# A gate's biased copy ahead of its tanh on ScalarE, and GpSimd waiting for the copy alone

## The chip, the cores and the metric

The kernel runs on one core of a Trainium2 chip. A core has five engines that run their own instruction lists side by side and meet at semaphores: TensorE (PE, matmuls into PSUM; its weight loads are shown as PEld), VectorE (DVE), ScalarE (ACT), GpSimd (POOL) and SyncE (SP, which issues the DMAs). Each engine takes its instructions strictly in the order of its list; an instruction that waits holds up all behind it. PSUM has eight banks of 128x512 float32 here, and GpSimd works on SBUF. The metric is the device time of one execution in microseconds (us); the median of several runs counts.

## What is computed

The input is 8 sequences of 256 tokens with 128 features. Two layers of the form `x = x + attention(xn) * silu(ffn(xn))` follow each other, with `xn` the layer norm of `x`. The change lies in the second layer's feed-forward part, a mixture of 32 routed experts (8 chosen per token) and a shared one:

```
gate = silu(einsum('th,ehi->eti', x, Wg) + bg[:, None, :])
up = einsum('th,ehi->eti', x, Wu) + bu[:, None, :]
down = einsum('eti,eih->eth', gate * up, Wd) + bd[:, None, :]
routed = einsum('te,eth->th', w_full, down)
return shared + routed
```

`w_full` holds the token's weight for each expert, zero for those not chosen. All experts are computed for all tokens.

## The kernel before

The 2048 tokens are worked through in 4 chunks of 512. For every chunk there is a first layer, the second layer's attention (in `max`, `score`, `values`, `back`, `norm` and `turn` steps) and the second layer's experts. The 32 experts are taken as 16 pairs of 64 inner features, so that a pair fills 128 partitions; the shared expert is a 17th, half-filled one. A step `gate/n`, `up/n` or `down/n` belongs to chunk n // 17 and pair n % 17.

One list of steps, `PROGRAM`, written out by hand, sets the order on all engines: each engine walks through it and picks what concerns it. `gate` stands for TensorE's gate matmul (L799), two ScalarE instructions and one GpSimd product; `up` for TensorE's second matmul (L806) and the two VectorE instructions of the function `expert`; `down` for the third matmul (L818). The list mixes these with the attention steps of the same or the next chunk, and gives each step its PSUM bank.

For pair n the work goes like this. TensorE puts the gate matmul into a bank. ScalarE reads the bank twice: first `gt` = tanh(half of the biased gate) (L1038), then `gb` = the biased gate itself (L1041). GpSimd multiplies `gb` in place by the tokens' weights `wb` of the pair's two experts (L1152); a DMA has brought `wb` from a scratch tensor in DRAM. VectorE makes h = (gt + 1) * gb (L1328), which is twice the weighted silu (the weights carry the half), and then h = (up + bu) * h (L1335), from the bank of the `up` matmul. TensorE's `down` matmul adds `wd` times h to one accumulating bank. `gt` and `gb` have two buffers each, `h1` three.

The semaphores around it: `s_gate_act` rises by one at each of ScalarE's two instructions, so it is at 2n + 1 when the first of pair n is done and at 2n + 2 when both are. GpSimd's product waits for 2n + 2 and for the weights; VectorE's L1328 waits for 2n + 2 and for the product (`s_ga_done`); the next user of the gate's bank waits for 2n + 2. ScalarE begins gate n when TensorE has finished its matmul and VectorE the second instruction of pair n - 2.

Other work on GpSimd: the masking of the exponentials (`affine_select`, L1145), some additions and subtractions (L1135, L1139), and the power in the norms (`pow`; L1156 after each half chunk of attention, L1113 and L1126 in the layer norms). VectorE also takes the maxima of the scores (L1352), turns and normalises the attention's output (L1371 to L1377), and makes the new `x1` of a chunk in the step `back0` (L1278, L1280, L1282); `minus` begins with the smaller of two tiles of negated maxima (L1359) and ends with what TensorE's L867 reads.

Of the kernel before, what the change touches and what calls it, by code (L numbers as in the profile page):

```python
# [8 lines left out]
ACT = mybir.ActivationFunctionType  # L9
# [167 lines left out]
def build(nc, t):  # L177

    with ExitStack() as ctx:
        def sb(name, shape, dt=F32):  # L180
            return ctx.enter_context(nc.sbuf_tensor(name, shape, dt))

        def sem(name):
            return ctx.enter_context(nc.semaphore(name))
# [40 lines left out]
        bgh = sb("bgh", [P, PAIRS + 1])  # L225
# [58 lines left out]
        gt = sb("gt", [P, 2, CHUNK])  # L284
# [126 lines left out]
        s_gate_act = sem("gate_act")  # L411
# [39 lines left out]
        def at(i, name, k):  # L451

            return i * PER[name] + k
# [5 lines left out]
        def side(c):  # L459

            return int(c == 1)

        def held(step):

            return BANK["out0", step[1]] if step[0] == "back0" else BANK.get(step, 0)

        def one_bank(step):

            return psum[:, BANK[step], :]

        def two_banks(step):

            return psum[:, BANK[step]:BANK[step] + 2, :]
# [5 lines left out]
        def group(c, b, g):  # L479

            return (c * CB + b) * GROUPS + g

        def unit(c, b, g, u):

            return 3 * group(c, b, g) + u
# [425 lines left out]
        def _(act):  # L911
            A = nc.scalar.activation
# [108 lines left out]
            for step in PROGRAM:  # L1021
                kind, c, *rest = step
                if kind in FRONT:
                    front(kind, c, held(step))
                elif kind == "setup":

                    act.wait_ge(s_lam_exp, 1)
                    A(lam_e[:, :, :], lam_e[:, :, :], ACT.Exp).then_inc(s_setup_act, 1)
                    act.wait_ge(s_setup_vec, N_SETUP_VEC)
                    act.wait_ge(s_weights_in, wall)  # L1030
                elif kind == "gate":
                    j = c % STEPS
                    rows = INNER if j == PAIRS else P
                    act.wait_ge(s_gate_ps, c + 1)
                    if c >= 2:

                        act.wait_ge(s_h_done, c - 1)
                    A(gt[0:rows, c % 2, :], one_bank(step)[0:rows, :], ACT.Tanh, bias=bgh[0:rows, j:j + 1], scale=0.5).then_inc(s_gate_act, 1)  # L1038

                    half, bias = (0.5, bgh) if j == PAIRS else (1.0, bg)  # L1040
                    A(gb[0:rows, c % 2, :], one_bank(step)[0:rows, :], ACT.Identity, bias=bias[0:rows, j:j + 1], scale=half).then_inc(s_gate_act, 1)  # L1041
                elif kind == "minus":
                    b = rest[0]
                    act.wait_ge(s_mrow_ps, at(c, "mrow_ps", b + 1))
                    A(mrows[:, b * SEQ:(b + 1) * SEQ], one_bank(step)[0:3 * HC, 0:SEQ], ACT.Copy).then_inc(s_mrow_sb, 1)
                elif kind == "score":
                    b, g, u = rest
                    n = group(c, b, g)
                    if n == 0 and u == 0:
                        act.wait_ge(s_var1, at(1, "var1", 1))  # L1050
                    if n >= 2 and u == 0:

                        act.wait_ge(s_pv_ps, n - 1)
                    act.wait_ge(s_sc_ps, 3 * n + u + 1)
                    dst, cols = (pk0[g % 2][:, 4 * u:4 * u + 4, :], SEQ) if u < 2 else (pk1[g % 2], P)
                    A(dst.rearrange("p (h m) q -> p m h q", m=2),  # L1056
                      two_banks(step).rearrange("p m (h q) -> p m h q", q=cols), ACT.Exp, scale=SCALE1).then_inc(s_pk_done, 1)
                elif kind == "norm":
                    b = rest[0]
                    act.wait_ge(s_oc_done, group(c, b, GROUPS))  # L1060
                    A(osq[:, :, :], oc[:, 2 * b:2 * b + 2, :], ACT.Square).then_inc(s_osq, 1)
                elif kind == "end":
                    act.wait_ge(s_acc_ps, (c + 1) * STEPS)
                    if c:
                        act.wait_ge(s_fg_done, c)
                    A(fth[:, :], psum[:, ACC, :], ACT.Tanh, bias=bdsh[:, :], scale=0.5).then_inc(s_fth_done, 1)
# [3 lines left out]
        def _(pool):  # L1070
# [38 lines left out]
            for step in PROGRAM:  # L1109
                kind, c, *rest = step  # L1110
                if kind == "norm0":
                    pool.wait_ge(s_var0, at(c, "var0", 1))
                    pw(rstd_of[side(c)][:, :], vare_of[side(c)][:, :], minus_half[:, 0:TILES], ALU.pow).then_inc(s_power, 1)  # L1113
                    pool.wait_ge(s_power, powers[0])
                    powers[0] += 1
                    pw(shift_of[side(c)][:, :], less_of[side(c)][:, :], rstd_of[side(c)][:, :], ALU.mult).then_inc(s_rstd0, 1)
                    if c == 0:
                        masks()

                        pool.wait_ge(s_xn0, TILES)  # L1120
                        pool.memset(v1[:, :, :, :], 0.0).then_inc(s_rooms, 1)
                        pool.wait_ge(s_rooms, 1)
                        pool.memset(v1[:, :, :, DV:DV + 1], 1.0).then_inc(s_rooms, 1)
                elif kind == "norm1":
                    pool.wait_ge(s_var1, at(c, "var1", 1))
                    pw(rstd_of[side(c)][:, :], vare_of[side(c)][:, :], minus_half[:, 0:TILES], ALU.pow).then_inc(s_power, 1)  # L1126
                    pool.wait_ge(s_power, powers[0])
                    powers[0] += 1
                    pw(shift_of[side(c)][:, :], less_of[side(c)][:, :], rstd_of[side(c)][:, :], ALU.mult).then_inc(s_rstd1, 1)
                elif kind in ("hidden0", "hidden1"):  # L1130
                    for n in range(2):
                        f = 2 * int(kind[6:]) + n
                        pool.wait_ge(s_ha_done[c % 2], at(c // 2, "ha_done", f + 1))
                        pool.wait_ge(s_hb_done[c % 2], at(c // 2, "hb_done", f + 1))
                        pw(ha_of[side(c)][:, f, :], ha_of[side(c)][:, f, :], hb_of[side(c)][:, f % 2, :], ALU.add).then_inc(s_hsum_done[c % 2], 1)  # L1135
                elif kind in ("queries1", "keys1"):
                    for n in ((0, 1) if kind == "queries1" else (2, 3)):
                        pool.wait_ge(s_part2, at(c, "part2", n + 1))
                        pw(parts[:, 2, n, :], qkf[:, n, :], parts[:, 1, n, :], ALU.subtract).then_inc(s_part3, 1)  # L1139
                elif kind == "score":  # L1140

                    b, g, u = rest
                    dst, heads = (pk0[g % 2][:, 4 * u:4 * u + 4, 0:P], 4) if u < 2 else (pk1[g % 2], GHC)
                    pool.wait_ge(s_pk_done, unit(c, b, g, u) + 1)
                    pool.affine_select(out=dst, in_=dst, compare_op=ALU.is_ge, fill=0.0, base=0,  # L1145
                                       pattern=[[0, heads], [1, P]], channel_multiplier=-1).then_inc(s_pk_masked, 1)
                elif kind == "gate" and c % STEPS < PAIRS:
                    j = c % STEPS
                    k = (c // STEPS * PAIRS + j) // 2
                    pool.wait_ge(s_gate_act, 2 * c + 2)  # L1150
                    pool.wait_ge(s_wb_in[k % 2], 32 * (k // 2 + 1))
                    pw(gb[:, c % 2, :], gb[:, c % 2, :], wb[:, k % 2, j % 2, :], ALU.mult).then_inc(s_ga_done, 1)  # L1152
                elif kind == "norm":
                    b = rest[0]
                    pool.wait_ge(s_ms_done, at(c, "ms_done", b + 1))
                    pw(orms[:, b, :, :], oms[:, b, :, :], minus_half[:, :].rearrange("p (a b) -> p a b", a=2), ALU.pow).then_inc(s_orms_done, 1)  # L1156
# [315 lines left out]
```

## Time and profile before

| what | value |
|---|---|
| timed runs | 476.57, 477.0 and 478.2 us, median 477.0 |
| span of the profiled execution, first to last instruction | 475.8 us |
| TensorE busy | 447.1 us, 94% |
| VectorE busy | 382.6 us, 80% |
| ScalarE busy | 280.1 us, 59% |
| GpSimd busy | 264.6 us, 56% |

The profiled execution has no time of its own beside its span; the median of the runs lies 1.2 us above that span. The profile gives each instruction's start and length, for idle time ahead of an instruction what ended it, and the chain of work that ended last: 70% of that chain is TensorE's, 17% VectorE's, 3% GpSimd's and 2% ScalarE's. Idle time of an engine costs nothing as long as nobody waits for that engine. TensorE's instructions overlap and their ends are modelled, so its busy share is not a share of its peak.

### The profile page before, as it was taken

What the parts mean: (1) busy time and instruction counts of PE and PEld (TensorE: products, weight loads), DVE (VectorE), ACT (ScalarE), POOL (GpSimd) and SP (SyncE); (2) the same over time, 40 slices, a digit from 0 to 9 for tenths busy, and PEclk for the clock granted to TensorE, in tenths of its full rate; (3) what the DMA queues carried; (4) which work ended last, traced back from release to release, by engine and by line L of the source; (5) the groups of instructions that cost most, each with busy time, mean ns of one, the idle gap of its engine ahead of it and who ended that gap; (6) DMA issues with size and microseconds to landing.
All of it is one profiled execution on the core that took longest, in us unless ns stands there. A gap on an engine that the chain in (4) does not pass through costs nothing.

```text
span 475.8 us, 8534 instructions
## 1 busy us (share of the span) xinstructions
PE 447.1 (94%) x3046; PEld 219.7 (46%) x3046; DVE 382.6 (80%) x814; ACT 280.1 (59%) x456; POOL 264.6 (56%) x236
## 2 busy tenths in 40 slices
PE   7898797799999999999979999999999999999995
PEld 5555345454444445454434544464434354434331
DVE  2545349988998898888978996879889999976894
ACT  3655465357657735738866544457784656567641
POOL 6140451136646675717854476626778467557982
PEclk9999799799999999999989999999999999999999
DMA  7910179847961810313677491014792653122100
GB/s 266 365 28 1 36 243 147 168 62 220 227 131 47 159 20 10 90 46 92 189 182 123 110 157 50 1 45 127 244 187 47 131 97 94 45 69 69 46 23 22
DMA packets 54952, 52.54 MB, mean 110 GB/s; under 512 B 5086, under 2 KB 44542, under 8 KB 54270
## 3 DMA queue, kind: packets, MB, share of 16 engines
q1 hardware_dynamic: 54910, 52.00, 45.8%
q8 instruction: 24, 0.39, 0.4%
q14 instruction: 18, 0.15, 0.1%
HBM read 37.47 MB, written 13.89 MB: 108 GB/s over the span
## 4 chain that ended last, share of the span: by engine, by line
PE 70%; DVE 17%; issue 4%; POOL 3%; ACT 2%; DMA 2%; POOLq 1%; SPq 1%; DVEq 0%; ACTq 0%
PE banks L799 10%; PE banks L806 9%; PE banks L818 8%; PE banks L837 8%; PE banks L889 6%; PE banks L738 3%; PE banks L729 3%; PE banks L753 3%; PE banks L732 3%; DVE nmax L1352 3%; PE banks L831 3%; PE banks L777 3%; PE banks L894 3%; DMA oc<-in_x 2%; DVE h L1328 2%
## 5 line engine op out<-in xcount | busy, mean ns | idle before, releaser
L1152 POOL TENSOR_TENSOR gb<-gb,wb 128x512 f32<-128x512 f32 x64 | 85.2, 1336 | 77.7 <-ACT gb L1041 70.0
L1056 ACT ACTIVATE pk<-banks 128x1024 f32<-128x1024 f32 x96 | 94.6, 1024 | 32.8 <-PE banks L837 31.2
L1145 POOL TENSOR_SCALAR_AFFINE_SELECT pk<-pk 128x512 f32<-128x512 f32 (+1 forms) x96 | 80.5, 851 | 39.0 <-ACT pk L1056 38.9
L1038 ACT ACTIVATE gt<-banks,bgh 128x512 f32<-128x512 f32 (+1 forms) x68 | 46.7, 686 | 76.2 <-PE banks L799 57.4
L1352 DVE TENSOR_REDUCE nmax<-banks 128x8 f32<-128x1024 f32 x64 | 76.1, 1216 | 5.8 <-PE banks L837 5.7
L799 PE MATMUL banks<-xnt,wg 128*128 128x512 f32 x128 | 67.8, 622 | 0.0
L806 PE MATMUL banks<-xnt,wu 128*128 128x512 f32 x128 | 65.7, 609 | 0.9 <-DVE out_tok L1410 0.7
L818 PE MATMUL banks<-h,wd 128*128 128x512 f32 x128 | 65.5, 610 | 0.8 <-DVE h L1335 0.8
L1335 DVE SCALAR_TENSOR_TENSOR h<-banks,bu,h 128x512 f32<-128x512 f32 x64 | 48.1, 751 | 12.3 <-PE banks L806 10.4
L1328 DVE SCALAR_TENSOR_TENSOR h<-gt,gb 128x512 f32<-128x512 f32 x64 | 50.7, 793 | 2.9 <-POOL gb L1152 2.8
L1156 POOL TENSOR_TENSOR orms<-oms,minus_half 128x32 f32<-128x32 f32 x8 | 43.9, 5483 | 10.3 <-DVE oms L1385 10.3
L1041 ACT ACTIVATE gb<-banks,bg 128x512 f32<-128x512 f32 x64 | 43.7, 683 | 0.0
L1352 DVE TENSOR_REDUCE nmaxf<-banks 128x8 f32<-128x1024 f32 x32 | 38.9, 1217 | 1.4 <-PE banks L837 1.3
L837 PE MATMUL banks<-ka,qa 50*128 50x128 bf16 x768 | 37.4, 220 | 2.6 <-DVE nmax L1352 2.3
L837 PE MATMUL banks<-qa,ka 53*128 53x128 bf16 (+1 forms) x512 | 32.5, 246 | 3.5 <-DVE hb L1249 2.6
L806 PEld LDWEIGHTS banks<-xnt,wu 128*128 128x128 f32 x128 | 22.9, 192 | 27.5 <-issue 19.1
L889 PE MATMUL banks<-pk,v 128*32 128x512 f32 x256 | 34.9, 618 | 0.5 <-POOL pk L1145 0.2
L837 PEld LDWEIGHTS banks<-ka,qa 50*128 50x128 bf16 x768 | 28.1, 96 | 14.5 <-issue 5.4
L837 PEld LDWEIGHTS banks<-qa,ka 53*128 53x128 bf16 x512 | 16.9, 94 | 35.1 <-issue 17.3
L818 PEld LDWEIGHTS banks<-h,wd 128*128 128x128 f32 x128 | 22.3, 189 | 22.4 <-issue 18.9
L799 PEld LDWEIGHTS banks<-xnt,wg 128*128 128x128 f32 x128 | 22.0, 191 | 20.2 <-issue 14.5
L1371 DVE STREAM_TRANSPOSE banks<-banks 128x512 f32<-128x512 f32 x32 | 23.1, 722 | 8.4 <-PE banks L894 8.4
(261 smaller groups left out, 678.0 us busy)
## 6 DMA issues: line engine op xcount, KB each, us to landing
wb<-wt_scratch SPq DMA_DIRECT2D x64, 256.0 KB, 4.1
parts_scratch<-parts SPq DMA_DIRECT2D x16, 384.0 KB, 3.1
qa<-parts_scratch SPq DMA_DIRECT2D x32, 192.0 KB, 5.4
ka<-parts_scratch SPq DMA_DIRECT2D x32, 192.0 KB, 6.5
parts_scratch<-parts SPq DMA_DIRECT2D x16, 256.0 KB, 3.3
parts_scratch<-parts SPq DMA_DIRECT2D x16, 128.0 KB, 2.7
ha<-in_wkq SPq DMA_DIRECT2D x1, 1024.0 KB, 4.9
wb<-in_wvo SPq DMA_DIRECT2D x1, 1024.0 KB, 7.6
```

Of the source, the lines that this page charges most:

```text
L799: m = mm(one_bank(("gate", n)), wg[:, j * P:(j + 1) * P], xnt1[:, c % 2, :], start=True, stop=True)
L806: mm(one_bank(("up", n)), wu[:, j * P:(j + 1) * P], xnt1[:, c % 2, :], start=True, stop=True).then_inc(s_up_ps, 1)
L818: m = mm(psum[:, ACC, :], wd[:, j, :], h1[:, n % HR, :], start=(j == 0), stop=False)
L837: last = mm(s[m][:, h, :], stat[half, b, h0 + h, row:row + P], move[half, b, h0 + h, tile0:tile0 + width], start=(h == 0 and not masked), ...
L889: mm(o[32 * hh:32 * hh + 32, :, :], v1[:, 2 * b, head, :], pk0[g % 2][:, 2 * hh:2 * hh + 2, :], start=True, stop=False, skip_group_check=True)
L1038: A(gt[0:rows, c % 2, :], one_bank(step)[0:rows, :], ACT.Tanh, bias=bgh[0:rows, j:j + 1], scale=0.5).then_inc(s_gate_act, 1)
L1056: A(dst.rearrange("p (h m) q -> p m h q", m=2), two_banks(step).rearrange("p m (h q) -> p m h q", q=cols), ACT.Exp, scale=SCALE1).then_inc ...
L1145: pool.affine_select(out=dst, in_=dst, compare_op=ALU.is_ge, fill=0.0, base=0, pattern=[[0, heads], [1, P]], channel_multiplier=-1).then_i ...
L1152: pw(gb[:, c % 2, :], gb[:, c % 2, :], wb[:, k % 2, j % 2, :], ALU.mult).then_inc(s_ga_done, 1)
L1328: link(V.scalar_tensor_tensor(out=h, in0=gt[0:rows, n % 2, :], scalar=1.0, in1=gb[0:rows, n % 2, :], op0=ALU.add, op1=ALU.mult))
L1335: V.scalar_tensor_tensor(out=h, in0=up, scalar=bu[0:rows, j:j + 1], in1=h, op0=ALU.add, op1=ALU.mult).then_inc(s_h_done, 1)
L1352: V.tensor_reduce(dst, src, AX, ALU.max, negate=True).then_inc(s_nmax_done, 1)
```

## The change

ScalarE's two instructions change places, and GpSimd's product waits for one of them in place of both. VectorE and TensorE wait as before for both. The list of steps, the banks and the buffers are unchanged.

```diff
                     if c >= 2:
 
                         act.wait_ge(s_h_done, c - 1)
-                    A(gt[0:rows, c % 2, :], one_bank(step)[0:rows, :], ACT.Tanh, bias=bgh[0:rows, j:j + 1], scale=0.5).then_inc(s_gate_act, 1)
-
                     half, bias = (0.5, bgh) if j == PAIRS else (1.0, bg)
                     A(gb[0:rows, c % 2, :], one_bank(step)[0:rows, :], ACT.Identity, bias=bias[0:rows, j:j + 1], scale=half).then_inc(s_gate_act, 1)
+                    A(gt[0:rows, c % 2, :], one_bank(step)[0:rows, :], ACT.Tanh, bias=bgh[0:rows, j:j + 1], scale=0.5).then_inc(s_gate_act, 1)
                 elif kind == "minus":
...
                     k = (c // STEPS * PAIRS + j) // 2
-                    pool.wait_ge(s_gate_act, 2 * c + 2)
+                    pool.wait_ge(s_gate_act, 2 * c + 1)
                     pool.wait_ge(s_wb_in[k % 2], 32 * (k // 2 + 1))
```

Only ScalarE's rows change places. Besides `gt` and `gb`, the names in them are: `banks` PSUM, `bg` and `bgh` the gate's bias and half of it, `hb` and `xn` tiles of the first layer's last steps, `pk` the exponentials of the scores, `tmp` the second norm's output with its `shift` and `rstd`, `osq` the squares for the attention's norm, `v` the attention's values, `mrows` the negated maxima.

ScalarE between the third chunk's first layer and its second norm (about 209 to 220 us), before:

```order
L977 ACTIVATE hb<-banks,bo 128x512
L981 ACTIVATE xn<-banks,hvs 128x128 x4
L1038 ACTIVATE gt<-banks,bgh 128x512
L1041 ACTIVATE gb<-banks,bg 128x512
L1056 ACTIVATE pk<-banks 128x2x2x256 x2
L1056 ACTIVATE pk<-banks 128x2x4x128
L925 ACTIVATE tmp<-x,shift,rstd 128x128 x4
```

and now:

```order
L977 ACTIVATE hb<-banks,bo 128x512
L981 ACTIVATE xn<-banks,hvs 128x128 x4
L1039 ACTIVATE gb<-banks,bg 128x512
L1040 ACTIVATE gt<-banks,bgh 128x512
L1055 ACTIVATE pk<-banks 128x2x2x256 x2
L1055 ACTIVATE pk<-banks 128x2x4x128
L925 ACTIVATE tmp<-x,shift,rstd 128x128 x4
```

Between the same neighbours the copy (L1039 now) stands ahead of the tanh (L1040 now); what GpSimd's product needs is the first of the two instructions behind the four of L981.

ScalarE around the last gates of the third chunk and the first of the fourth (about 386 to 397 us), before:

```order
L1061 ACTIVATE osq<-oc 128x512
L1011 ACTIVATE v<-banks 128x32x16 x2
L1038 ACTIVATE gt<-banks,bgh 64x512
L1041 ACTIVATE gb<-banks,bgh 64x512
L1038 ACTIVATE gt<-banks,bgh 128x512
L1041 ACTIVATE gb<-banks,bg 128x512
L1045 ACTIVATE mrows<-banks 96x256
L1038 ACTIVATE gt<-banks,bgh 128x512
L1041 ACTIVATE gb<-banks,bg 128x512
```

and now:

```order
L1060 ACTIVATE osq<-oc 128x512
L1011 ACTIVATE v<-banks 128x32x16 x2
L1039 ACTIVATE gb<-banks,bgh 64x512
L1040 ACTIVATE gt<-banks,bgh 64x512
L1039 ACTIVATE gb<-banks,bg 128x512
L1040 ACTIVATE gt<-banks,bgh 128x512
L1044 ACTIVATE mrows<-banks 96x256
L1039 ACTIVATE gb<-banks,bg 128x512
L1040 ACTIVATE gt<-banks,bgh 128x512
```

Three pairs turn round; the rows on 64 partitions are the shared expert's, for which GpSimd has no product. All other rows keep their places.

## Rows read from the trace of the kernel before

**Rows 1.** page, busy us (share of the span) and instructions of each engine

```profile
PE 447.1 (94%) x3046; PEld 219.7 (46%) x3046; DVE 382.6 (80%) x814; ACT 280.1 (59%) x456; POOL 264.6 (56%) x236
```

**Rows 2.** waits: engine, line and what ended them, us in total, times, longest us

```profile
POOL gb L1152 <- ACT gb L1041: 70.0, 42, 7.0
...
DVE h L1328 <- POOL gb L1152: 2.8, 4, 1.4
```

**Rows 3.** groups of one shape: count, busy us, mean ns, idle us before, releaser

```profile
L1152 POOL TENSOR_TENSOR gb<-gb,wb 128x512 f32<-128x512 f32 x64 | 85.2, 1336 | 77.7 <-ACT gb L1041 70.0 <-DMA wb<-wt_scratch 7.7
...
L1328 DVE SCALAR_TENSOR_TENSOR h<-gt,gb 128x512 f32<-128x512 f32 x64 | 50.7, 793 | 2.9 <-POOL gb L1152 2.8
L1335 DVE SCALAR_TENSOR_TENSOR h<-banks,bu,h 128x512 f32<-128x512 f32 x64 | 48.1, 751 | 12.3 <-PE banks L806 10.4
...
L1156 POOL TENSOR_TENSOR orms<-oms,minus_half 128x32 f32<-128x32 f32 x8 | 43.9, 5483 | 10.3 <-DVE oms L1385 10.3
```

**Rows 4.** busy us in stretches: from:to, length, PE, PEld, DVE, ACT, POOL, clock, DMA

```profile
258.70:280.60 21.90, 21.90 (x203) 11.46 (x198) 21.43 (x27) 9.96 (x16) 13.92 (x9) 1.00 0.65 115
348.40:391.60 43.20, 43.05 (x349) 19.65 (x346) 41.86 (x73) 25.74 (x36) 29.15 (x23) 1.00 0.61 112
```

**Rows 5.** timeline 380 to 400: start us, us, engine, line, operation, count, idle before

```profile
381.96 0.69 ACT L1038 ACTIVATE gt<-banks,bgh 128x512 f32<-128x512 f32 x1 [1.22 <-PE banks L799]
...
382.54 0.68 ACT L1041 ACTIVATE gb<-banks,bg 128x512 f32<-128x512 f32 x1
...
382.93 0.68 DVE L1328 SCALAR_TENSOR_TENSOR h<-gt,gb 128x512 f32<-128x512 f32 x1
383.30 1.44 POOL L1152 TENSOR_TENSOR gb<-gb,wb 128x512 f32<-128x512 f32 x1 [1.22 <-ACT gb L1041]
...
396.50 1.82 POOL L1152 TENSOR_TENSOR gb<-gb,wb 128x512 f32<-128x512 f32 x1 [0.49 <-ACT gb L1041]
396.50 0.68 DVE L1328 SCALAR_TENSOR_TENSOR h<-gt,gb 128x512 f32<-128x512 f32 x1
...
399.16 0.62 PE L837 MATMUL banks<-qa,ka 53*128 53x256 bf16 x12 [0.27 <-DVE nmax L1352]
```

**Rows 6.** timeline 411 to 424, product first

```profile
413.39 1.27 POOL L1152 TENSOR_TENSOR gb<-gb,wb 128x512 f32<-128x512 f32 x1 [1.73 <-ACT gb L1041]
...
414.14 1.05 DVE L1328 SCALAR_TENSOR_TENSOR h<-gt,gb 128x512 f32<-128x512 f32 x1
...
418.48 2.50 POOL L1152 TENSOR_TENSOR gb<-gb,wb 128x512 f32<-128x512 f32 x2 [0.44 <-ACT gb L1041]
418.53 1.31 DVE L1359 TENSOR_TENSOR banks<-nmax,nmaxf 128x64 f32<-128x64 f32 x1
...
421.03 0.28 PE L867 MATMUL banks<-ident_h,mparts 128*96 128x128 bf16 x2 [0.79 <-DVE mparts L1364]
```

**Rows 7.** timelines 264 to 276 and 366 to 380, VectorE first

```profile
267.12 0.68 DVE L1328 SCALAR_TENSOR_TENSOR h<-gt,gb 128x512 f32<-128x512 f32 x1
267.15 1.78 POOL L1152 TENSOR_TENSOR gb<-gb,wb 128x512 f32<-128x512 f32 x1 [0.22 <-ACT gb L1041]
...
370.17 0.68 DVE L1328 SCALAR_TENSOR_TENSOR h<-gt,gb 128x512 f32<-128x512 f32 x1
...
370.71 1.27 POOL L1152 TENSOR_TENSOR gb<-gb,wb 128x512 f32<-128x512 f32 x1 [1.07 <-ACT gb L1041]
```

**Rows 8.** timeline 143 to 152, first of the ten places

```profile
146.29 0.68 DVE L1328 SCALAR_TENSOR_TENSOR h<-gt,gb 128x512 f32<-128x512 f32 x1
...
146.69 1.42 POOL L1152 TENSOR_TENSOR gb<-gb,wb 128x512 f32<-128x512 f32 x1 [1.73 <-ACT gb L1041]
```

**Rows 9.** timeline 209 to 224, around the sum that makes x1

```profile
212.98 0.69 DVE L1280 SCALAR_TENSOR_TENSOR yk<-xn,yk 128x512 f32<-128x512 f32 x1
...
213.71 0.69 DVE L1282 TENSOR_TENSOR x<-x,yk 128x512 f32<-128x512 f32 x1
...
214.15 1.38 POOL L1152 TENSOR_TENSOR gb<-gb,wb 128x512 f32<-128x512 f32 x1 [7.00 <-ACT gb L1041]
```

## The prediction

> **What bounds the kernel now.** I read the busy times first, then the list of waits, then the groups of instructions, and last the timeline at the places where VectorE and GpSimd run side by side. TensorE is busy 94% of the span, VectorE 80%, ScalarE 59% and GpSimd 56% [rows 1]. So TensorE sets the time, VectorE runs close behind it, and GpSimd mostly waits. What the change aims at is easy to see: GpSimd's weighted gate (`gb` times `wb`, L1152) waited 70.0 us in 42 places for ScalarE's `gb`, the largest wait of the trace [rows 2]. But its only reader, VectorE's first expert instruction (L1328), waited for GpSimd in 4 places only, 2.8 us in all, at most 1.4 us at once [rows 2, 3]. The large wait is therefore that of an engine with time to spare.
>
> Two stretches show how close VectorE is: it is busy 21.43 of 21.90 us from 258.7, and 41.86 of 43.20 us from 348.4, with TensorE at 21.90 and 43.05 in the same stretches [rows 4]. Neither can make up there for what the other loses.
>
> **Part 1: the copy comes first, GpSimd starts sooner.** In one gate the tanh starts at 381.96 and the copy at 382.54, so the copy begins 0.58 us sooner when it is first [rows 5]. ScalarE's sum for a gate stays, as both instructions are still there (tanh and copy each near 0.69 us), and everything queued behind the pair on ScalarE stays where it was. VectorE's L1328 and TensorE's next use of the gate's bank wait for both, which end when they did. GpSimd's product moves up by 0.58 us where GpSimd had that much idle time, and by its idle time where it had less (0.49 us at 396.50, 0.44 at 418.48, 0.22 at 267.15) [rows 5, 6, 7]; in 22 of the 64 gates it waited for something else and stays. That is at most 42 times 0.58, or 24 us, of GpSimd time, all of it taken from idle time. A product costs 1.27 us when nothing disturbs it [rows 6].
>
> What does it bring to the end? The four waits of L1328 are 2.8 us; each can shrink by 0.58 at most, so 2.3 us is the upper bound, and it is VectorE time. VectorE stands idle 12.3 us ahead of L1335, nearly all of it for TensorE's `up` matmul [rows 3], so time won at L1328 is mostly waited out one instruction later. I take 0 of it. GpSimd's longest instruction, the power in `norm` (L1156, 5.48 us, eight times), waited each time for VectorE's `oms` [rows 3], not for a product ahead of it; so a product that ends sooner doesn't start it sooner, and the tail of the kernel, which hangs on the last of them, stays.
>
> **Part 2: who goes first on VectorE and GpSimd.** This is where I expect the change to act. L1328 reads two tiles from SBUF (`gt` and `gb`). It takes 0.68 us where it was first, as at 382.93 [rows 5]; its mean is 0.79 [rows 3]. The timeline tells why. Where GpSimd's product was already running, VectorE's instruction stretched until the product was over: at 414.14 it took 1.05 us and ended 0.53 us behind the product's end at 414.66; at 418.53 a small minimum of two tiles (L1359), next to a product begun at 418.48, took 1.31 us [rows 6]. Where VectorE was first, it kept its 0.68 us and the product stretched: 1.82 us in place of 1.27 at 396.50 and 1.78 at 267.15 [rows 5, 7]. So one of the two is held up, and the later one pays. 
>
> Now the product starts up to 0.58 us sooner, while VectorE's instruction of the gate before it does not. Wherever the product began 0 to 0.58 us behind VectorE's instruction, the order turns round, and VectorE pays instead of GpSimd. I find ten such places, from 146.29, with the product 0.40 us behind, to 396.50, with both in the same moment [rows 5, 8]. New end of VectorE's instruction: new start of the product, plus 1.27, plus 0.53 [rows 6]. Five lie where VectorE has no idle time before TensorE needs it:
> - 382.93: product at 383.30 less 0.58 is 382.72; it ends at 383.99, VectorE at 384.52 and not at 383.61: 0.91 us [rows 5].
> - 396.50: product at 396.01; VectorE ends at 397.81 and not 397.18: 0.63 us. TensorE waited here for VectorE anyway, 0.27 us at 399.16 [rows 5].
> - 370.17: product at 370.13, ahead by only 0.04 us; VectorE ends at 371.93 and not 370.85: 1.08 us [rows 7].
> - 267.12: product at 266.93; VectorE ends at 268.73 and not 267.80: 0.93 us [rows 7].
> - 213.71: the sum that makes `x1` of the next chunk (L1282). The product, ready at 213.57, waits for VectorE's instruction from 212.98 to 213.67 and then goes ahead of L1282, to about 214.80; L1282 ends at 215.33 and not 214.40: 0.93 us [rows 9]. The statistics of the chunk's second norm read `x1`, so all of that norm follows from it.
>
> Together 4.5 us. The other five are followed by idle time of VectorE such as that ahead of L1335 [rows 3], or lie inside a delay already counted; I take 0 and keep up to 0.5 for the upper end. One term goes the other way: the product at 418.48 moves up by its 0.44 us of idle time, the L1359 that it held ends 0.44 sooner, and TensorE waited 0.79 us for what follows (421.03) [rows 6]. L1328 at 414.14 would no longer be held either, but that time is spent waiting for the same product, so 0.44 is all.
>
> How much of the 4.5 us reaches the end? Nothing in the trace shows TensorE's lead directly. If it is always as long as the delay, none does; if it is nil, all of it. TensorE's own waits of 0.27 and 0.79 us [rows 5, 6] say that at some places the lead is nil, and VectorE's 41.86 of 43.20 us from 348.4 say that it can't be won back there; against it, the order at 370.17 turns by only 0.04 us, and each delay that TensorE takes over shifts the places behind it. I take 60%, nearer to all than to none: 2.7 us. Less 0.44 this is 2.3 us.
>
> **The sum.** The profiled span is 475.8 us; the runs' median of 477.0 lies 1.2 us above it, for what is around the span and the spread of runs. 475.8 + 2.3 = 478.1 in the span, 479.3 as a run. I forecast **slower, 479.3 us**.
>
> **Rivals.**
> *No difference.* TensorE's lead takes up what VectorE loses, and what remains of it (0.5 to 1 us) stands against the 0.44 won: 476.6 to 478.3. For it: from 348.4 no wait of TensorE's for VectorE shows, it is busy 43.05 of 43.20 us [rows 4]. Against it: an engine without idle time shows no lead either. The edit could also fail to do what it says, if the product's start hung on the weights' transfer; 70.0 us of its waits are put down to ScalarE [rows 2], so this is unlikely, and it too gives 477.0.
> *Faster.* The decisive place is the same lock: if moving the product up takes more holds from VectorE than it makes, VectorE gains. Holds that go: 0.44 at L1359 and 0.38 at 414.14; with the waits of L1328 (at most 2.3) the sum is 3.1 us; with half of it reaching the end the time is 475.4, with all of it 473.9. At 0.9 us a place, it decides from the point where no more than three of the ten places turn round. Against it: ten places stand within 0.58 us, and only two holds go.
>
> **How the numbers follow.** About 0.3%, or 1.4 us, is what a measurement can tell from no change. Slower by more than that (above 478.4): 0.55. No difference: 0.32. Faster: 0.13. The low end of the range is 475.6, which leaves out the faster rival; the high end is 477.0 + 4.5 + 0.5 - 0.44 = 481.6, all holds reaching the end.
>
> **What the profile of the changed kernel would show.** Right: GpSimd's wait for ScalarE's copy falls by some 20 us; the group of L1152 loses its mean (1.336 us, toward 1.27) while the mean of L1328 rises above 0.793 and single L1328 rows of 1.3 to 1.8 us appear beside a product that began just ahead; VectorE's busy time rises by 3 to 6 us; the chain has more VectorE. Wrong: L1328's mean stays or falls (then holds are not turned round, and the faster rival or no difference follows), or it rises by 4 us in sum and the span doesn't (then TensorE's lead took it). What would upset all of this is a step that I take as fixed: VectorE's place relative to ScalarE drifts after the first turned place, so that later places are dealt anew.

## The result, and the profile after

The changed kernel takes 480.69 us (median of 4 runs, 480.35 to 481.78), the kernel before 476.78 us (median of 4, 475.64 to 478.2). The ratio is 1.0096, with a 95% interval from 1.0068 to 1.0123: it is slower, by 3.9 us in the medians (their quotient alone is 1.0082). The span of the profiled execution grew from 475.8 to 478.6 us.

The page of the kernel after: busy time of each engine (beside [rows 1]), and the chain of work that ended last, which had 70% of TensorE's and 17% of VectorE's work before:

```profile
PE 447.2 (93%) x3046; PEld 218.8 (46%) x3046; DVE 389.2 (81%) x814; ACT 280.5 (59%) x456; POOL 264.5 (55%) x236
...
PE 65%; DVE 21%; issue 4%; POOL 3%; ACT 3%; DMA 2%; POOLq 1%; SPq 1%; DVEq 0%; ACTq 0%
```

The list of waits and the groups of one shape after, beside [rows 2, 3] (L1327 and L1334 are now what L1328 and L1335 were, L1151 is the product):

```profile
POOL gb L1151 <- ACT gb L1039: 56.6, 34, 7.0
```

```profile
L1327 DVE SCALAR_TENSOR_TENSOR h<-gt,gb 128x512 f32<-128x512 f32 x64 | 55.9, 874 | 1.9 <-POOL gb L1151 1.6 <-PE banks L818 0.2
L1334 DVE SCALAR_TENSOR_TENSOR h<-banks,bu,h 128x512 f32<-128x512 f32 x64 | 48.1, 751 | 11.2 <-PE banks L806 9.1
...
L1151 POOL TENSOR_TENSOR gb<-gb,wb 128x512 f32<-128x512 f32 x64 | 84.4, 1324 | 64.5 <-ACT gb L1039 56.6 <-DMA wb<-wt_scratch 7.5
L1155 POOL TENSOR_TENSOR orms<-oms,minus_half 128x32 f32<-128x32 f32 x8 | 43.9, 5484 | 13.6 <-DVE oms L1384 13.6
```

GpSimd's wait fell by 13.4 us, as the change means it to. All of that is idle time. VectorE waits 1.0 us less for GpSimd's product ahead of `h1 * gb` (the instruction h = (gt + 1) * gb); it pays with 5.2 us more in that one line (mean 0.793 to 0.874 us), and with 6.6 us of busy time in all.

The timeline of the kernel after, at five of the places where the order turned round (start us, length us); these answer to [rows 5, 7, 8, 9]:

```profile
145.80 1.27 POOL L1151 TENSOR_TENSOR gb<-gb,wb 128x512 f32<-128x512 f32 x1 [1.15 <-ACT gb L1039]
145.98 1.63 DVE L1327 SCALAR_TENSOR_TENSOR h<-gt,gb 128x512 f32<-128x512 f32 x1
...
214.46 1.27 POOL L1151 TENSOR_TENSOR gb<-gb,wb 128x512 f32<-128x512 f32 x1 [6.99 <-ACT gb L1039]
214.61 1.67 DVE L1281 TENSOR_TENSOR x<-x,yk 128x512 f32<-128x512 f32 x1
...
269.47 1.27 POOL L1151 TENSOR_TENSOR gb<-gb,wb 128x512 f32<-128x512 f32 x1 [2.19 <-ACT gb L1039]
269.65 1.63 DVE L1327 SCALAR_TENSOR_TENSOR h<-gt,gb 128x512 f32<-128x512 f32 x1
269.80 0.40 PE L837 MATMUL banks<-ka,qa 50*128 50x128 bf16 x8 [0.73 <-DVE nmax L1351]
...
370.61 1.27 POOL L1151 TENSOR_TENSOR gb<-gb,wb 128x512 f32<-128x512 f32 x1 [0.48 <-ACT gb L1039]
370.65 1.78 DVE L1327 SCALAR_TENSOR_TENSOR h<-gt,gb 128x512 f32<-128x512 f32 x1
...
399.00 1.47 DVE L1327 SCALAR_TENSOR_TENSOR h<-gt,gb 128x512 f32<-128x512 f32 x1
...
402.44 0.61 PE L837 MATMUL banks<-qa,ka 53*128 53x256 bf16 x12 [1.06 <-DVE nmax L1351]
```

The product now keeps its 1.27 us at each of them (the last one's begins at 398.66), and VectorE's instruction, which took 0.68 us at each of these places, lasts until some 0.5 us behind the product's end: it is held. TensorE shows waits for VectorE right behind: 0.73 us at 269.80, and 1.06 at 402.44 where it was 0.27. The stretches of [rows 4] show the same in sums:

```profile
258.70:280.60 21.90, 20.13 (x187) 10.48 (x186) 21.45 (x25) 9.08 (x15) 11.50 (x8) 1.00 0.71 125
348.40:391.60 43.20, 42.06 (x351) 18.50 (x344) 41.72 (x66) 24.02 (x33) 26.80 (x22) 1.00 0.64 118
```

VectorE is as busy as before, while TensorE, which had next to no gaps, lost 1.77 and 0.99 us.

**Where along the program it is lost.** The table takes single TensorE matmuls and gives their start in a kernel less the start of the same matmul in the kernel before, in us. The first column is its start in the kernel before; the other kernels are experiments, described below.

| start before | after | early at five | early at other five | late at eleven | before, three waits | late at eleven, one wait |
|---|---|---|---|---|---|---|
| 99.97 | -0.31 | -0.13 | +0.66 | -0.17 | -1.33 | +0.47 |
| 182.66 | +0.95 | -0.12 | +1.95 | -0.16 | -1.17 | +0.47 |
| 220.55 | +1.80 | +0.78 | +1.89 | -0.17 | -1.17 | +0.47 |
| 250.01 | -0.69 | -1.27 | -0.23 | -2.72 | -4.82 | -3.53 |
| 272.55 | +0.97 | -0.57 | -0.36 | -2.97 | -5.08 | -3.48 |
| 333.13 | +1.35 | -0.56 | +0.02 | -2.98 | -5.09 | -3.48 |
| 339.01 | +0.49 | -0.56 | -0.84 | -2.98 | -5.95 | -3.48 |
| 369.71 | +0.48 | -0.55 | -0.82 | -3.02 | -4.92 | -3.51 |
| 387.02 | +2.39 | +1.37 | -0.82 | -3.01 | -4.91 | -3.51 |
| 401.10 | +3.28 | +2.72 | -0.23 | -3.02 | -4.91 | -3.51 |
| 421.03 | +2.81 | +2.73 | -0.22 | -3.48 | -5.77 | -3.97 |
| 472.37 | +2.81 | +2.72 | -0.22 | -3.48 | -4.74 | -3.98 |

The +2.81 is a balance: the order turned at eleven places, and TensorE loses at all but one of them (at 282.62 VectorE was held for 0.69 us, and TensorE's matmuls did not move). At 386.58 VectorE came so late that the product was all but over; it was not held, and TensorE lost 0.1 us. TensorE wins 2.5 us between 220 and 250, 0.9 at 339 and 0.5 at 421.

**What was won at 250.** Timeline of the kernel before, around the first layer's router of the last chunk:

```profile
241.41 2.50 POOL L1152 TENSOR_TENSOR gb<-gb,wb 128x512 f32<-128x512 f32 x2
241.41 1.30 DVE L1230 TENSOR_TENSOR lexp<-top 128x8 f32<-128x8 f32 x1
242.64 1.33 DVE L1232 TENSOR_TENSOR lexp<-logit,top 128x32 f32<-128x32 f32 x1
...
246.66 0.70 PE L837 MATMUL banks<-qa,ka 53*128 53x256 bf16 x12 [2.56 <-DVE hb L1249]
247.29 1.93 PE L889 MATMUL banks<-pk,v 128*32 128x512 f32 x8
```

and of the kernel after:

```profile
242.87 1.29 DVE L1229 TENSOR_TENSOR lexp<-top 128x8 f32<-128x8 f32 x1
242.87 2.52 POOL L1151 TENSOR_TENSOR gb<-gb,wb 128x512 f32<-128x512 f32 x2
244.09 0.18 DVE L1231 TENSOR_TENSOR lexp<-logit,top 128x32 f32<-128x32 f32 x1
...
247.35 0.62 PE L837 MATMUL banks<-qa,ka 53*128 53x256 bf16 x12 [1.46 <-DVE hb L1248]
247.89 1.07 PE L889 MATMUL banks<-pk,v 128*32 128x512 f32 x8
```

Two products in a row held two tiny subtractions before; now the second subtraction slips in between them, by a few hundredths of a microsecond, and takes 0.18 us. TensorE waits 1.10 us less, and its next matmuls take half as long. The stretch from 248 to 250 us, first before, then after (TensorE's granted clock stands behind GpSimd's busy time):

```profile
248.00:250.00 2.00, 2.00 (x16) 0.39 (x8) 0.00 (x0) 1.04 (x2) 1.53 (x2) 0.50 1.24 166
```

```profile
248.00:250.00 2.00, 2.00 (x27) 0.76 (x26) 0.47 (x1) 1.72 (x2) 0.85 (x2) 1.00 1.20 184
```

Before, behind the idle 2.56 us, the granted clock was 0.50, its lower level (1.2 GHz); after, behind 1.46 us, it stayed at 1.00 (2.4 GHz). From the start of L837 at 246.66 (247.35) to its next one at 250.01 (249.32) it is 3.35 us before and 1.97 after, so the clock is worth 1.4 us here, more than the wait. The length of the wait is not all that decides it: of two experiments below in which TensorE waited 1.79 us here behind the same matmuls, one kept the granted clock of 1.00 (early at five places) and one fell to 0.50 (zeros, late).

### The profile page after: what moved, and what is told of

It is laid out like the page before. It is cut to its first block, busy times and chain, and to the rows that moved or that the text cites. A ratio compares the mean times of both kernels' runs of the same rounds, so it can differ in the third digit from the quotient of the medians.

```text
span 478.6 us, 8534 instructions
## 1 busy us (share of the span) xinstructions
PE 447.2 (93%) x3046; PEld 218.8 (46%) x3046; DVE 389.2 (81%) x814; ACT 280.5 (59%) x456; POOL 264.5 (55%) x236
## 4 chain that ended last, share of the span: by engine, by line
PE 65%; DVE 21%; issue 4%; POOL 3%; ACT 3%; DMA 2%; POOLq 1%; SPq 1%; DVEq 0%; ACTq 0%
PE banks L806 9%; PE banks L799 9%; PE banks L818 8%; PE banks L837 7%; PE banks L889 5%; DVE nmax L1351 5%; PE banks L777 3%; PE banks L753 3%; PE banks L738 3%; DVE h L1327 3%; PE banks L729 3%; PE banks L732 3%; PE banks L894 2%; PE banks L831 2%; DVE nmaxf L1351 2%
## 5 line engine op out<-in xcount | busy, mean ns | idle before, releaser
L1151 POOL TENSOR_TENSOR gb<-gb,wb 128x512 f32<-128x512 f32 x64 | 84.4, 1324 | 64.5 <-ACT gb L1039 56.6
L1039 ACT ACTIVATE gb<-banks,bg 128x512 f32<-128x512 f32 x64 | 44.0, 687 | 71.5 <-PE banks L799 58.2
L1327 DVE SCALAR_TENSOR_TENSOR h<-gt,gb 128x512 f32<-128x512 f32 x64 | 55.9, 874 | 1.9 <-POOL gb L1151 1.6
L1334 DVE SCALAR_TENSOR_TENSOR h<-banks,bu,h 128x512 f32<-128x512 f32 x64 | 48.1, 751 | 11.2 <-PE banks L806 9.1
L1040 ACT ACTIVATE gt<-banks,bgh 128x512 f32<-128x512 f32 (+1 forms) x68 | 46.5, 683 | 0.0
L837 PE MATMUL banks<-ka,qa 50*128 50x128 bf16 x768 | 37.4, 220 | 3.2 <-DVE nmax L1351 2.9
L837 PE MATMUL banks<-qa,ka 53*128 53x128 bf16 (+1 forms) x512 | 32.0, 245 | 3.5 <-DVE hb L1248 1.5
L837 PEld LDWEIGHTS banks<-ka,qa 50*128 50x128 bf16 x768 | 28.1, 96 | 15.2 <-issue 5.8
L837 PEld LDWEIGHTS banks<-qa,ka 53*128 53x128 bf16 x512 | 16.9, 94 | 34.6 <-issue 15.9
```

What stands on the lines that cost most here:

```text
L837: last = mm(s[m][:, h, :], stat[half, b, h0 + h, row:row + P], move[half, b, h0 + h, tile0:tile0 + width], start=(h == 0 and not masked), ...
L1327: link(V.scalar_tensor_tensor(out=h, in0=gt[0:rows, n % 2, :], scalar=1.0, in1=gb[0:rows, n % 2, :], op0=ALU.add, op1=ALU.mult))
L1334: V.scalar_tensor_tensor(out=h, in0=up, scalar=bu[0:rows, j:j + 1], in1=h, op0=ALU.add, op1=ALU.mult).then_inc(s_h_done, 1)
```

## The experiments

Each was timed in five rounds beside the kernel before; ratios are against those runs, with 95% intervals. The theory is that VectorE's instructions with two inputs in SBUF and GpSimd's product hold each other up, that the one issued first goes through, and that the earlier product now wins at about ten places. A hold is the time by which VectorE's instruction is stretched. The rivals are that the early start or ScalarE's new order costs by itself, or that TensorE's lead takes up the holds.

| kernel | us (runs) | ratio | profiled span |
|---|---|---|---|
| order of ScalarE alone | 476.78 (12) | 1.0000 [0.9976, 1.0024] | 475.7 |
| early at five places | 481.53 (6) | 1.0112 [1.0079, 1.0145] | 478.5 |
| early at the other five | 477.06 (12) | 1.0015 [0.9991, 1.0039] | 475.6 |
| late at eleven, early elsewhere | 475.08 (12) | 0.9973 [0.9954, 0.9993] | 472.3 |
| zeros for the product, early | 473.89 (10) | 0.9950 [0.9924, 0.9975] | 471.2 |
| zeros for the product, late | 474.94 (12) | 0.9967 [0.9938, 0.9995] | 472.0 |
| late at twelve, three waits | 475.49 (12) | 0.9969 [0.9949, 0.9990] | 473.4 |
| before, three waits | 474.23 (12) | 0.9967 [0.9947, 0.9988] | 471.1 |
| early, behind each h1 | 505.43 (6) | 1.0598 [1.0559, 1.0637] | 503.6 |
| late, behind each h1 | 505.05 (6) | 1.0611 [1.0577, 1.0645] | 502.9 |
| late at eleven, one wait | 473.81 (12) | 0.9949 [0.9926, 0.9971] | 471.8 |
| before, one wait | 475.47 (12) | 0.9969 [0.9945, 0.9993] | 474.0 |

**1. ScalarE's order alone.** The copy first, GpSimd waits for both as before:

```diff
-                    pool.wait_ge(s_gate_act, 2 * c + 1)
+                    pool.wait_ge(s_gate_act, 2 * c + 2)
```

> ScalarE makes the copy first and the tanh second, but GpSimd's product waits for both, as in the kernel before. Theory (the products that start sooner get ahead of VectorE and hold it): no product moves, so the time is that of the kernel before, 476.8 us within 1.4, and L1327's mean stays near 0.79 us. Rival (ScalarE's new order itself costs, by the tanh coming last): about 480.7 us, as after the change.

No difference, and the h group is the old one to the last digit (by shape):

```profile
L1327 DVE SCALAR_TENSOR_TENSOR h<-gt,gb 128x512 f32<-128x512 f32 x64 | 50.7, 793 | 2.9 <-POOL gb L1151 2.8
```

So the order on ScalarE costs nothing, and all of the loss hangs on GpSimd's earlier start.

**2. Early at the five places that the prediction priced**, late everywhere else (counting products from 0):

```diff
+                    pool.wait_ge(s_gate_act, 2 * c + (1 if gates(c) in (19, 27, 43, 46, 49) else 2))
```

> The changed order on ScalarE; GpSimd's product waits for the copy alone in five gates only, those of the prediction's five places (the products that began at 214.15, 267.15, 370.71, 383.30 and 396.50 before), and for both in the other 59. Theory: these five carry the loss, 4 to 5 us of VectorE and most of it on the end: 479 to 481 us. Rival (the loss is spread over all the products that start sooner, or comes from elsewhere): five of 64 gates give at most 0.5 us, 476.8 to 477.5 us.

```profile
L1327 DVE SCALAR_TENSOR_TENSOR h<-gt,gb 128x512 f32<-128x512 f32 x64 | 55.2, 862 | 2.9 <-POOL gb L1151 2.8
```

Five early starts cost as much as 64. VectorE's instructions at the five places grew by 0.98, 0.92, 1.09, 0.93 and 0.83 us, 4.75 in all. TensorE's steps in the table's second kernel, taken at each place, are 0.90, 0.92, 1.29, 0.63 and 0.82: 4.56 us, so TensorE had no lead to speak of at these places (a sixth hold that they brought about, 0.47 us near 387, took it another 0.53). The 2 us won at 250 are there too: behind the shift of 0.8 us that race, with a margin of a few hundredths, came out the other way; that the shift did it isn't shown.

**3. Early at the other five**, which the prediction took at 0: the same line with products 10, 14, 30, 36 and 47.

> The same, with the product early only at the other five of the ten places (146.69, 177.26, 282.75, 328.56 and 386.85 before). The prediction priced them at 0 for the end, at most 0.5 us: 476.8 to 477.5 us, although VectorE's L1327 and L1393 are held there for 3 us in sum. Rival (whatever VectorE loses, TensorE loses): 479 us or more.

No difference, but not because the places are harmless: the table has +1.3 us from 99.97 to 182.66, behind two of them. VectorE was held for 4.0 us in five places (0.95, 0.94, 0.70, 0.56 and 0.83), and TensorE lost 2.3 of it (1.3, then 0.4 and 0.6; none behind 282.62); it won 2.1 us up to 250 and 0.9 at 339, where two other holds went. A total of nothing was made of losses and gains of 2 to 3 us.

**4. Late at eleven places, early at the other 53.** The ten, and product 28 (269.65 after):

```diff
+                    pool.wait_ge(s_gate_act, 2 * c + (1 if gates(c) not in (10, 14, 19, 27, 28, 30, 36, 43, 46, 47, 49) else 2))
```

> The changed order on ScalarE; the product waits for both at the ten places and at the gate behind 267.15 (270.48 before), which turned round as well after the change, and for the copy alone in the other 53 gates. Theory: no hold on VectorE is made and those at 418.53 and 414.14 still go, so the time is that of before or a little less: 475 to 477 us. Rival (the loss is spread over all gates): 53 of 64 of it, near 480 us.

```profile
L1327 DVE SCALAR_TENSOR_TENSOR h<-gt,gb 128x512 f32<-128x512 f32 x64 | 49.7, 776 | 1.9 <-POOL gb L1151 1.6 <-PE banks L818 0.2
```

All of the loss is gone, and the kernel is a little faster than before. It wins 2.6 us between 220 and 250 and 0.5 at 421, at no cost in between. So the loss was at these places and nowhere else. The traces give it a larger lead (3.5 us) than the medians (2.0) or the ratio (1.3), as single executions differ.

**5 and 6. GpSimd writes zeros in place of the product**, with the early and with the late start:

```diff
-                    pw(gb[:, c % 2, :], gb[:, c % 2, :], wb[:, k % 2, j % 2, :], ALU.mult).then_inc(s_ga_done, 1)
+                    pool.memset(spare[:, c % 2, :], 0).then_inc(s_ga_done, 1)
```

> The changed kernel (GpSimd starts as soon as the biased copy is there), but in place of the product GpSimd writes zeros into a spare tile of its own and reads nothing; the weighting of a gate by its expert's weight is left out of the result. Theory, that two reads collide: h1 * gb and its like take their 0.68 us at all eleven places that were stretched (mean of the first h group near 0.70 us, not 0.87), VectorE's busy time falls to about 372 to 376 us in all, and the time is the same as that of the twin below within 0.3% (estimate 472 to 476 us). Rival, that the early start itself costs (another order of the wake-ups, whatever GpSimd does): the difference of about 4 us between early and late start stays between this kernel and its twin.

> The twin: the kernel before (GpSimd waits for the tanh and the copy), with the same zeros into a spare tile in place of the product; the weighting of a gate by its expert's weight is left out of the result. Theory, that two reads collide: no multiplication of h is stretched, VectorE's busy time is some 6 to 10 us under the 382.6 of the kernel before, and the time is 1 to 4 us under the kernel before (473 to 476 us) and equal to its early twin within 0.3%. Rival, early start costs by itself: this one is about 4 us (0.8%) faster than its early twin.

With nothing for GpSimd to read, the early start costs nothing; the two differ by 0.2% with overlapping intervals. Both expectations were too low for VectorE: its busy time is 378.5 and 378.7 us, and the mean of `h1 * gb` in the early one is 0.765 us. GpSimd's masks still read there, and beside one, begun at 432.60, `h1 * gb` took 1.08 us. Timeline with zeros and early start:

```profile
146.32 1.35 POOL L1152 MEMSET spare<- 128x1500 uint8 x1 [1.13 <-ACT gb L1040]
146.53 0.68 DVE L1328 SCALAR_TENSOR_TENSOR h<-gt,gb 128x512 f32<-128x512 f32 x1
...
213.70 1.35 POOL L1152 MEMSET spare<- 128x1500 uint8 x1 [6.92 <-ACT gb L1040]
213.86 0.69 DVE L1282 TENSOR_TENSOR x<-x,yk 128x512 f32<-128x512 f32 x1
...
241.99 1.78 DVE L1239 CAST topf<-topi 128x8 f32<-128x8 uint32 x1
```

GpSimd starts just ahead of VectorE as in the changed kernel, and VectorE keeps its 0.68 us. That rules out the early start as such. The memset lasts 1.35 us, about as long as the product, so it is not a matter of GpSimd's time either: what the memset lacks are the product's reads. (It also writes another tile, as bytes; a reading instruction with that output was not run.) The Trainium skill (SBUF — State Buffer, section "Who interferes with whom") says that a VectorE instruction with two SBUF inputs contends with GpSimd's reads and not with a GpSimd instruction that only writes; the rows agree. It also says that copies and casts can enter two-port modes, in which they contend with GpSimd. The cast of 128x8 took 0.17 us in the kernel before and takes 1.78 here, beside two memsets, which fits; that it ran in such a mode no row shows.

**7. Late at twelve, and three products behind what they held.** Product 22 late as well; 23, 37 and 53 wait until the VectorE instruction ahead has ended:

```diff
+                    if gates(c) == 23:
+                        pool.wait_ge(s_um_done, at(3, "um_done", 1))
+                    if gates(c) in (37, 53):
+                        pool.wait_ge(s_mp_done, at(c // STEPS, "mp_done", 2))
```

> The late start at the eleven places as in the run with late start at eleven (475.1 us), and at a twelfth (product 22); products 23, 37 and 53 also wait until the VectorE instruction that they held there (L1229 by 1.13 us, L1358 by 1.11 and 0.99 us) has ended. Theory, that TensorE takes nearly all of a delay of VectorE in these stretches: some 2 to 3 us off, 472 to 473 us. Rival, that the product, started some 1 us later, is itself waited for or collides with the next instruction in the row: 475 us or more, with the stretch on another line of VectorE.

The rival holds: nothing beyond the late start at eleven. A product moved back meets the next instruction with two SBUF inputs: `h1 * gb` grew by 1.08 us at 342.89 and by 0.95 at 418.70.

**8. The same three waits in the kernel before**, nothing else changed.

> The kernel before, in its own order of ScalarE and with its late start, and only the three added waits for products 23, 37 and 53. Theory: the three holds (in the kernel before 1.15 us near 244 us, 1.05 near 336 and 0.4 near 418) go, 2 to 2.5 us less, 474.5 us. Rival, that these holds had slack or that the product moves onto the next VectorE instruction: 476.5 to 477.5 us, the same as before.

Faster than before by 0.3%. Its column of the table says which wait did it: 3.65 us from 220 to 250, where TensorE's wait for `hb` fell from 2.56 to 0.26 us; the others won 0.86 each (339, 421) and gave back 1.03 each (369, 472). This profiled execution was also 1.33 us ahead at 99.97, before any of these edits, so its span flatters it.

```profile
243.21 0.62 PE L837 MATMUL banks<-qa,ka 53*128 53x256 bf16 x12 [0.26 <-DVE hb L1253]
...
344.20 1.27 POOL L1156 TENSOR_TENSOR gb<-gb,wb 128x512 f32<-128x512 f32 x1 [1.09 <-ACT gb L1041]
...
344.52 1.50 DVE L1332 SCALAR_TENSOR_TENSOR h<-gt,gb 128x512 f32<-128x512 f32 x1
```

**9 and 10. Every product behind the h1 of the pair before**, by a constant count of VectorE's link semaphore, with early and late start:

```diff
+                    if c:
+                        pool.wait_ge(s_dve_link, H1_LINKS[c - 1])
```

> The changed kernel, and each of GpSimd's products also waits until VectorE's first expert instruction of the pair before has ended (the count of VectorE's link semaphore at that instruction, a constant for each pair). Theory, that the loss is the turned order alone: with VectorE always first, the first h group goes back to a mean of 0.72 to 0.77 us (masks and additions of GpSimd still hold some), no h instruction is stretched beside a product, and the time is under the kernel before, 473 to 475.5 us, within 0.3% of its late twin. Rival: the products, now up to 0.7 us later, are waited for (GpSimd's share of VectorE's waits rises from 2 to over 6 us) or meet the next two-input instruction in the row (the minimum of the maxima, the sums of the router, the output norm), 477 us or more.

> The kernel before, with the same added wait of each product for VectorE's first expert instruction of the pair before. Theory, turned order alone: as its early twin within 0.3%, 473 to 475.5 us, first h group at a mean of 0.72 to 0.77 us. Rival, the products are late or meet the next two-input instruction: 477 us or more; if the early start has a worth of its own once VectorE goes first, the early twin is 0.5 to 2 us faster than this one.

Both theories missed: 28 us slower. The wait stands in GpSimd's list, and what is queued behind it waits along. Waits and timeline of the early one (L1335 is `h1 * gb` here, L1159 the product):

```profile
POOL gb L1159 <- issue: 87.6, 18, 10.3
...
POOL gb L1159 <- DVE h L1335: 22.7, 10, 6.4
...
DVE h L1335 <- POOL gb L1159: 10.4, 12, 3.3
```

```profile
233.27 1.26 POOL L1159 TENSOR_TENSOR gb<-gb,wb 128x512 f32<-128x512 f32 x1 [6.05 <-issue]
...
237.96 2.90 POOL L1150 TENSOR_SCALAR_AFFINE_SELECT pk<-pk 128x512 f32<-128x512 f32 x4
...
238.74 1.93 PE L895 MATMUL banks<-pk,v 128*32 128x512 f32 x8 [4.33 <-POOL pk L1150]
```

One product waited 6.05 us (from 227.22 on); behind it stood a power for the norm, two sums and the masks that TensorE needs, and TensorE waited 4.33 us for the masks, then ran at the lower clock (L895 took 1.93 us and not 1.07). Over the whole profiled execution TensorE is idle for 48.0 us in place of 28.7 and busy for 455.6 in place of 447.1. The early start makes no difference in this pair either.

**11 and 12. One wait, for product 23 alone**, with the late start at eleven, and in the kernel before:

```diff
+                    if gates(c) == 23:
+                        pool.wait_ge(s_um_done, at(3, "um_done", 1))
```

> The kernel with the late start at eleven places (475.1 us, ratio 0.9973), and product 23 alone also waits until VectorE's two small subtractions of the router (they take 0.09 us each when free) and the products behind them have ended. Theory, that the stall of TensorE around 244 to 250 us is made by product 23 there and by nothing else: TensorE's wait for hb goes from some 1.5 us under 0.5 us, and the time is 1 us below the run without that wait, 473.5 to 474.5 us, ratio to the kernel before 0.993 to 0.997. Rival, that the product moved back is needed at once or the gain is lost further on, as in the run with three such waits: 475 us or more.

> The kernel before, its own order and its late start, with the one added wait for product 23. Theory, that of the three waits tried together only this one brings anything (the other two won 0.9 us each at the minimum of the maxima and lost 1.0 us each at the next h1 * gb): the same as the run with all three within 0.3%, 474.2 us; TensorE's wait of 2.56 us for hb falls under 0.5 us and the clock stays at its upper level from 244 to 250 us. Rival, that the other two are needed: 475.5 us or more.

In the kernel before this one wait does what the three do by the ratios (0.9969 beside 0.9967); by the medians it is 1.2 us behind them, 475.47 us, just short of the 475.5 from which the rival was to hold. The traces speak for the one wait: it wins 3.64 us from 220 to 250, as the three do, and the other two come to nothing. The subtractions took 0.17 and 0.18 us when free, not 0.09. With the late start at eleven it is the fastest version that computes the reference, 0.5% under the kernel before and, by the two ratios, 1.5% under the changed one. Its TensorE works through the stretch that had the stall, at the upper clock (windows):

```profile
244.00:250.00 6.00, 6.00 (x54) 3.13 (x52) 5.14 (x15) 4.50 (x7) 4.96 (x6) 1.00 1.02 172
```

## Why the prediction came out as it did

The forecast was slower, 479.3 us and 478.1 in the span; measured are 480.69 and 478.6. Step by step:

- **Part 1, no gain from GpSimd's earlier start: right.** GpSimd's wait fell, L1327 waits 1.0 us less, and the idle time ahead of L1334 went from 12.3 to 11.2 us. In the pair of experiments 5 and 6, where no product collides, the early start is worth 1.05 us in the medians, which the intervals don't separate from nothing. The fall of the wait was put at some 20 us and is 13.4.
- **Part 2, the order turns round and VectorE pays: right, and shown** by experiments 1, 2, 4, 5 and 6. The prices were 0.91, 0.63, 1.08, 0.93 and 0.93 us; the rows after give 0.93, 0.79, 1.10, 1.06 and 0.98. Even the place with a margin of 0.04 us turned (370.65).
- **"I take 60%": this step failed.** At the places that it was applied to, TensorE took 4.56 of 4.75 us in experiment 2, nearly all. The argument against it, that TensorE's lead may take some, had no row behind it; the windows of [rows 4], with both engines all but without gaps, spoke for all of it.
- **"The other five ... I take 0": also mis-sized.** Three of them, 146.29, 176.88 and 328.56, moved TensorE by 0.43, 0.84 and 0.38 us in the changed kernel; only 282.62 moved it by nothing while VectorE was held. The total of 0 in experiment 3 is true for another reason.
- **An eleventh place was missed**, 269.65. Its product stood 0.85 us behind VectorE before, outside the 0.58 that were searched; but the hold at 266.08 made VectorE late, and the order turned there too, for 0.95 us. The last sentence of the prediction named this drift, its sum had nothing for it.
- **The holds that go: two were named, two larger ones not.** L1359 at 418.53 is won as predicted (0.47 against 0.44 us). L1232 at 242.64 and the L1359 at 336.49 also went, and with the first TensorE's drop to the lower clock: 2.5 and 0.9 us.

TensorE's losses come to 7.2 us in the changed kernel (0.4, 0.8, 0.9, 1.9, 0.4, 1.3, 0.6, 0.1 and 0.8 along the program) and its gains to 4.0; with a start that lies 0.3 us ahead this gives the 2.8 of the table. That the predicted 2.3 is near it is luck in part: a share that was too small, places left out, and gains not seen went against each other. The rival of no difference fell with TensorE's lead; its range of 476.6 to 478.3 was also not the sum of its terms, which is 477.1 to 477.6 (477.0 + 0.5 to 1 - 0.44). The rival of a faster kernel had the right mechanism, holds that go, and these gave TensorE 4.0 us where it had 3.1 at most; but eleven places turned, ten of them with a hold, far past its point of three.

What stays open: the medians differ by 3.9 us and the two profiled spans by 2.8. Single executions of the kernel before range over some 5 us (474.0 to 479.5 in 33 runs), and the profile shows one of them; part of that range is seen in the first 100 us, where the profiled executions of kernels with no edit there stand between 1.3 us ahead of it and 2.0 behind. The granted clock differs there: from 87.8 to 93.4 us it is 0.50 in the kernel before and 1.00 in the one furthest ahead (before, three waits), and from 37.9 to 41.3 us it is 1.00 in the kernel before and 0.50 in the one furthest behind (before, one wait). Whether the hold at 242.64 and the drop of the clock at 248 us come in every execution of the kernel before isn't known; both traces with its timing (its own and experiment 1) have them, and the clock fell in experiment 6 as well, behind a wait of 1.79 us, where 1.79 and 1.81 us in experiments 2 and 3 left it at 1.00.

## What to carry to other kernels

A large wait of an engine that nobody waits for is no reserve: starting it sooner changes only whom it meets. Where GpSimd reads SBUF beside VectorE instructions with two SBUF inputs, write down both start times at each meeting and see which margins are smaller than the shift; each one that turned with a product here cost about the rest of the product, and nearly all of it reached the end where TensorE and VectorE had no gaps. If such a meeting has to be ordered, order that one meeting with a wait: a rule for all of them put idle time into GpSimd's list, and cost 28 us.

## What was not expected of the hardware

- Holding up an instruction of 0.18 us cost TensorE 2.5 us: the wait grew by 1.1 us, and behind the longer gap (2.56 in place of 1.46 us) the granted clock was 0.50, which cost another 1.4. Why it fell isn't settled, as a gap of 1.79 us came with either level.
- A memset of GpSimd's leaves VectorE's products of two SBUF tiles alone (0.68 us), but a cast of 128x8 elements beside two of them took 1.6 us longer.
- Not every GpSimd instruction that reads SBUF holds VectorE: `h1 * gb` keeps its 0.68 us beside the long power on 128x32 elements (kernel before):

```profile
461.36 5.43 POOL L1156 TENSOR_TENSOR orms<-oms,minus_half 128x32 f32<-128x32 f32 x1 [0.53 <-DVE oms L1385]
461.79 0.68 DVE L1328 SCALAR_TENSOR_TENSOR h<-gt,gb 128x512 f32<-128x512 f32 x1
```
